# Side work of a pipelined attention kernel moved to other tiles, and row scaling moved from GpSimd to VectorE

**Trace summary.** One profiled execution on the slowest core, in us unless ns is written; L12 is line 12 of the kernel. 1 busy time (PEld: TensorE's weight loads), 2 busy tenths in 40 slices (PEclk: granted clock), 3 DMA queues, 4 the chain that ended last, 5 costly groups with the idle time before them and its releaser, 6 DMA issues.

```text
span 2728.8 us, 70483 instructions
## 1 busy us (share of the span) xinstructions
PE 2510.2 (92%) x21633; PEld 2275.8 (83%) x21634; DVE 1566.6 (57%) x5115; ACT 1658.2 (61%) x4906; POOL 1697.2 (62%) x2063
## 2 busy tenths in 40 slices
PE   1799999999999999999999999919999999999998
PEld 1688888888888888888888889818888888888887
DVE  4576777777677777777777775552333333333332
ACT  1677777777787777877777777743333333333333
POOL 5667777777777777777777775434444444444444
PEclk9899999999999999999999999969999999999999
DMA  2111111111111111111111110082222222222222
GB/s 62 34 27 26 30 28 30 32 25 35 26 30 28 31 29 27 34 27 31 27 32 28 24 26 15 19 263 35 38 36 36 36 37 37 35 36 37 37 37 29
DMA packets 124203, 101.73 MB, mean 37 GB/s; under 512 B 48309, under 2 KB 113013, under 8 KB 123826
## 3 DMA queue, kind: packets, MB, share of 16 engines
q0 software_dynamic: 41856, 41.42, 9.2%
q1 hardware_dynamic: 82098, 57.12, 8.6%
HBM read 59.15 MB, written 39.05 MB: 36 GB/s over the span
## 4 chain that ended last, share of the span: by engine, by line
PE 66%; ACT 12%; DVE 9%; issue 6%; POOL 5%; DMA 2%; ACTq 0%; POOLq 0%; SPq 0%; DVEq 0%
PE bank L1146 18%; PE bank L1001 11%; PE bank L1012 10%; PE bank L1162 10%; PE bank L1026 5%; ACT prob L829 4%; PE bank L1036 3%; PE bank L1155 3%; PE bank L979 3%; ACT qh L824 2%; ACT wz L835 2%; DVE parts L1236 2%; POOL n L684 2%; ACT pT L843 2%; DVE qh L1273 2%
## 5 line engine op out<-in xcount | busy, mean ns | idle before, releaser
L1001 PE MATMUL bank<-kT,qh 128*120 128x262 f32 x4320 | 738.5, 301 | 8.0 <-DVE qh L1273 8.0
L1012 PE MATMUL bank<-wz,prob 121*88 121x120 f32 x5184 | 686.4, 268 | 38.4 <-ACT wz L835 33.4
L1012 PEld LDWEIGHTS bank<-wz,prob 121*88 121x88 f32 x5184 | 589.1, 158 | 72.6 <-ACT wz L835 71.4
L1001 PEld LDWEIGHTS bank<-kT,qh 128*120 128x120 f32 x4320 | 573.6, 185 | 42.8 <-issue 42.6
L843 ACT ACTIVATE pT<-bank 88x360 f32<-88x360 f32 (+1 forms) x864 | 400.6, 464 | 322.8 <-PE bank L1012 321.0
L1297 DVE TENSOR_REDUCE nmax<-bank 120x1 f32<-120x262 f32 x864 | 367.3, 425 | 329.0 <-PE bank L1001 320.6
L923 ACT ACTIVATE sg<-bank 128x256 f32<-128x256 f32 x414 | 158.6, 383 | 522.6 <-PE bank L1146 522.6
L1146 PE MATMUL bank<-wgu,x_hi 128*128 x1242 | 465.1, 429 | 1.4 <-DVE x_lo L1519 1.4
L647 POOL TENSOR_TENSOR q_full<-qs,late 128x840 f32<-128x840 f32 (+1 forms) x256 | 401.3, 1589 | 74.6 <-DVE qh L1273 45.6
L829 ACT ACTIVATE prob<-bank,nmax 120x262 f32<-120x262 f32 x864 | 406.4, 470 | 44.4 <-DVE nmax L1297 43.1
L756 POOL DMA_INDIRECT out<-yo,to_row x138 | 220.9, 1601 | 332.6 <-DVE yo L1532 295.3
(11 more groups left out here) (171 smaller groups left out, 3492.4 us busy)
## 6 DMA issues: line engine op xcount, KB each, us to landing
xr<-x SPq DMA_DIRECT2D x32, 281.2 KB
wgu<-WgT SPq DMA_DIRECT2D x8, 768.0 KB, 12.3
wgu<-WuT SPq DMA_DIRECT2D x8, 768.0 KB, 14.5
wd<-WdT SPq DMA_DIRECT2D x1, 4608.0 KB, 29.0
x_in<-xs SPq DMA_DIRECT2D x32, 133.4 KB
x_res<-xs SPq DMA_DIRECT2D x32, 132.0 KB
out<-hres SPq DMA_DIRECT2D x32, 132.0 KB
n_rows<-n SPq DMA_DIRECT2D x32, 132.0 KB
```

The costliest lines, as they stand in the source:

```text
L1001: ins = pe.matmul(score_bank(r)[0:ROWS, 0:KEEP], qh[:, q, ROWS * r:ROWS * r + ROWS], kT[:, (4 * odd + k) * KEEP:(4 * odd + k + 1) * KEEP], ...
L1012: ins = pe.matmul(turned_bank(b, r)[0:TILE, H * n * t:H * n * (t + 1)].rearrange("p (h q) -> p h q", h=H), prob[0:ROWS + 1, (b * RT + r) % ...
```

**Old kernel.**

| what | before |
|---|---|
| TensorE, matmul busy in the span | 2510.2 us (92%) |
| ScalarE busy | 1658.2 us (61%) |
| VectorE busy | 1566.6 us (57%) |
| GpSimd busy | 1697.2 us (62%) |
| first scores on the chain that ended last, at | 75.02 us |
| ScalarE query copy L824, mean, 100 to 1550 us | 873 ns, 218 times |
| VectorE query remainder L1273, mean, same stretch | 1068 ns, 218 times |
| VectorE row operations of 88 x 192 (L1323), mean, same stretch | 340 ns |
| GpSimd waiting for the residual's rows (L664), same stretch | 104.9 us in 26 waits |

**Task.**

```python
# 1. keep the 262 best of 375 rows in each batch
xn = layernorm(x) * gamma + beta
_, idx = top_k(xn @ w + b, 262)
h = take_along_axis(x, idx)                       # 32 x 262 x 192
# 2. talking-heads attention, 12 heads of 16
q, k, v = split(layernorm(h) @ w_qkv + b_qkv)     # q times 16 ** -0.5
a = einsum('bhnd,bhmd->bhnm', q, k)
a = softmax(einsum('bhnm,hg->bgnm', a, w_l) + b_l)
a = einsum('bhnm,hg->bgnm', a, w_w) + b_w
h = h + (a @ v) @ w_proj + b_proj
# 3. eight experts, the best two of each row
n2 = layernorm(h)
top2, weights = softmax(top_k(n2 @ router_w.T, 2))
h = h + sum over experts of weight * (silu(n2 @ Wg.T) * (n2 @ Wu.T)) @ Wd.T
```

**Modification.**

- The tiles of side work move. q's copies go from tiles 11, 12, 15, 16, 25, 26, 0, 7 (remainders one tile later) to 7, 9, 19, 20, 3, 3, 5, 5 (remainders at 9, 12, 20, 21, 5, 7, 9, 9). Dot products go from tile 5 to tile 3, and the ranking from three tiles of two counts to five tiles of single counts, the last with two.
- The mixing stands four tiles behind the scores, with six buffers of probabilities in place of five and five mixing matrices in place of four.
- The scaled query has three buffers in place of two. GpSimd scales the fourth group of a batch, and adds the residual's bias, at the start of its next round; slot numbers are sent a round later, in two parts.
- The rows of the first norm (hn) and of the second (n2) are made on VectorE, in tiles 19 and 17; before, GpSimd made them.
- Lead-in: constants are filled later, each ranked batch is scattered before the next is scored, and the bias rows of qh are written before the first transpose.

```diff
-P_RING = 5
-Z_RING = 4
+P_RING = 6
+Z_RING = 5
-LAG_T = 3
+LAG_T = 4
+Q_RING = 3
...
-        PROJ, N2T, ROUTE, POS = 8, 16, 18, 23
-        HN, HNT, QQ, KK, VV = 0, 1, 3, 5, 10
-        AV = (19, 4)
-        VALUES_OUT = (23, 7)
-        STATS, MEANS, DOTS, WIDE, TURN, RANK = 3, 4, 5, 10, 11, (14, 15, 18)
-        FIRST_HALVES = {1: 1, 2: 5, 3: 8}
+        PROJ, N2T, ROUTE, POS = 9, 18, 20, 24
+        HN, HNT, QQ, KK, VV = 19, 1, 3, 5, 11
+        AV = (19, 5)
+        VALUES_OUT = (23, 8)
+        STATS, MEANS, DOTS, WIDE, TURN, RANK = 1, 2, 3, 11, 13, (14, 15, 16, 17, 18, 18)
...
-        HALF_SLOTS = {(0, 0): 11, (0, 1): 12, (1, 0): 15, (1, 1): 16, (2, 0): 25, (2, 1): 26, (3, 0): RT, (3, 1): RT + 7}
-        assert all(HALF_SLOTS[g, j] >= min(RT, GT * (g + 1)) for g in range(NG) for j in range(2))
-        def halves(b, r, behind, nxt, this, prev):
-            own = [(b, g, j) for (g, j), at in HALF_SLOTS.items() if at + behind == r + RT and this and prev]
-            own += [(b, g, j) for g, at in FIRST_HALVES.items() for j in range(2) if at + behind == r and this and not prev]
-            return own + [(b + 1, g, j) for (g, j), at in HALF_SLOTS.items() if at + behind == r and nxt]
+        HALF_SLOTS = {(0, 0): (7, 9), (0, 1): (9, 12), (1, 0): (19, 20), (1, 1): (20, 21),
+                      (2, 0): (RT + 3, RT + 5), (2, 1): (RT + 3, RT + 7), (3, 0): (RT + 5, RT + 9), (3, 1): (RT + 5, RT + 9)}
+        FIRST_HALVES = {1: (1, 2), 2: (5, 6), 3: (6, 7)}
+        assert all(HALF_SLOTS[g, j][0] >= min(RT, GT * (g + 1)) for g in range(NG) for j in range(2))
+        def halves(b, r, step, nxt, this, prev):
+            own = [(b, g, j) for (g, j), at in HALF_SLOTS.items() if at[step] == r + RT and this and prev]
+            own += [(b, g, j) for g, at in FIRST_HALVES.items() for j in range(2) if at[step] == r and this and not prev]
+            return own + [(b + 1, g, j) for (g, j), at in HALF_SLOTS.items() if at[step] == r and nxt]
...
-            for s in range(AHEAD):
-                sel_score(s)
-            scatter(0)
+            sel_score(0)
             ch.link(pool.memset(qs[:], 0.0))
             ch.link(pool.memset(zsum[:], 1.0))
             ch.link(pool.memset(rz[:], 1.0))
-            ch.link(pool.memset(hres[:], 0.0))
-            ch.link(pool.memset(n2[:], 0.0))
-            ch.link(pool.memset(lg[:], 0.0))
+            scatter(0)
+            pool.sem_inc(prep_ready, 1)
+            for s in range(1, AHEAD):
+                sel_score(s)
             scatter(1)
-            ch.link(pool.memset(ones[:], 1.0))
-            ch.link(pool.affine_select(out=upper[:], in_=ones[0:TILE, 0:TILE], compare_op=ALU.is_gt, fill=0.0,
-                                       base=0, pattern=[[1, TILE]], channel_multiplier=-1))
-            ch.link(pool.iota(iota8[:], pattern=[[0, 3], [1, E]], base=0, channel_multiplier=0,
-                              allow_small_or_imprecise_dtypes=True))
-            ch.link(pool.memset(valid[:], 1.0))
-            ch.link(pool.affine_select(out=valid[:], in_=valid[:], compare_op=ALU.is_gt, fill=0.0, base=KEEP,
-                                       pattern=[[-TILE, 3], [0, E]], channel_multiplier=-1))
-            ch.link(pool.iota(run[:], pattern=[[REGION, E]], base=0, channel_multiplier=0,
-                              allow_small_or_imprecise_dtypes=True))
-            ch.link(pool.iota(idc[:], pattern=[[TILE, 3]], base=0, channel_multiplier=1,
-                              allow_small_or_imprecise_dtypes=True))
-            pool.sem_inc(prep_ready, 1)
-            scatter(2)
+            def route_consts():
...
-            def hn_make(b):
-                wait(pool, hnT_psum, b)
-                wait_apart(pool, x_in_loaded, 32 * b + 32, pool_passed)
-                for t in range(3):
-                    n = SIZES[t]
-                    for to, of in ((slice(0, C), slice(0, C)), (slice(C, DUP), slice(CA, C))):
-                        ins = pool.tensor_scalar(hn[0:n, t, to], x_in[0:n, t, of], x_in[0:n, t, C:C + 1], x_in[0:n, t, C + 1:C + 2],
-                                                 ALU.subtract, ALU.mult)
-                ins.then_inc(hn_ready, 1)
-                pool.wait_ge(hn_ready, b + 1)
...
                 k = b * NG + g
-                wait(pool, qh_lo, 2 * (k - 1))
+                wait(pool, qh_lo, 2 * (k - Q_RING + 1))
...
-                c.link(pool.tensor_tensor(rb[:], rb[:], ra[:], ALU.add))
-                wait(pool, n2T_psum, b)
-                wait_apart(pool, n_stored, 64 * b + 64, pool_passed)
-                for t in range(3):
-                    ins = pool.tensor_scalar(n2[:, t, :], hres[:, t, :], mv2[:, t, 0:1], rb[:, t:t + 1], ALU.subtract, ALU.mult)
-                ins.then_inc(n2_ready, 1)
-                pool.wait_ge(n2_ready, b + 1)
...
             def body(b, odd, prev, this, nxt, nxt2):
+                sent = b >= 2
+                if sent:
+                    pool.wait_ge(slots_ready, b - 1)
+                if prev and this:
+                    q_scaled(b, 3)
+                if prev:
+                    residual(b - 1)
+                if sent:
+                    send_ids(b - 2, 0, 2)
                 if nxt:
                     pool.wait_ge(qs_ready, b + 2)
                     q_scaled(b + 1, 0)
-                    k_again(b + 1, 1 - odd)
                 if b + AHEAD < B:
                     sel_score(b + AHEAD)
                 if nxt:
+                    k_again(b + 1, 1 - odd)
                     q_scaled(b + 1, 1)
                 if prev:
                     normalize(b - 1)
                 if nxt:
                     q_scaled(b + 1, 2)
-                if this:
-                    residual(b)
-                if nxt:
-                    q_scaled(b + 1, 3)
-                if nxt2:
-                    hn_make(b + 2)
                 if b + AHEAD < B:
                     scatter(b + AHEAD)
-                if prev:
-                    if b == 1:
-                        pool.wait_ge(ids_zeroed, 16 * (BLANKS + 2))
-                    send_ids(b - 1)
-            hn_make(0)
+                if sent:
+                    send_ids(b - 2, 2, 4)
+                if b == 1:
+                    pool.wait_ge(ids_zeroed, 16 * (BLANKS + 2))
             pool.wait_ge(w_loaded, 32)
             pool.wait_ge(qs_ready, 1)
             q_scaled(0, 0)
             k_again(0, 0)
             q_scaled(0, 1)
-            hn_make(1)
+            scatter(2)
             for g in range(2, NG):
                 q_scaled(0, g)
+            route_consts()
             later_consts()
             batches_ahead(pool, body)
+            send_ids(B - 1, 0, 6)
...
-            hnT_out(0)
-            q_out(0)
-            k_out(0, 0)
             for row in BL_ROWS:
                 ins = nc.scalar.activation(qh[row:row + 1, 3, :].rearrange("p (r h q) -> p r h q", r=RT, h=H),
                                            blr[row:row + 1, :].unsqueeze(1).unsqueeze(3).to_broadcast([1, RT, H, QT]), ACT.Copy)
             ins.then_inc(bl_hi, 1)
+            hnT_out(0)
+            q_out(0)
+            k_out(0, 0)
...
-            dve.memset(prob[:], 0.0)
-            dve.memset(qh[CB:CA, 3, :].bitcast(F32), 0.0)
-            ch = Chain(dve, dve_prep, 0)
-            ch.mark(dve.memset(kT[CB:CA, :].bitcast(F32), 0.0))
-            ch.sync()
-            dve.memset(prob[96:128, :, 0:KEEP], 1.0)
-            for parity in range(2):
-                at = (4 * parity + 3) * KEEP
-                for row in BL_ROWS:
-                    ins = dve.memset(kT[row:row + 1, at:at + KEEP].bitcast(F32), 1.0)
-            ins.then_inc(prep_ready, 1)
+            ch.mark(dve.memset(prob[:], 0.0))
...
+            def hn_make(b):
+                wait(dve, hnT_psum, b)
+                dve.wait_ge(x_in_loaded, 32 * b + 32)
+                for t in range(3):
+                    n = SIZES[t]
+                    for to, of in ((slice(0, C), slice(0, C)), (slice(C, DUP), slice(CA, C))):
+                        ins = dve.tensor_scalar(hn[0:n, t, to], x_in[0:n, t, of], x_in[0:n, t, C:C + 1], x_in[0:n, t, C + 1:C + 2],
+                                                ALU.subtract, ALU.mult)
+                ins.then_inc(hn_ready, 1)
...
+            def n2_out(b):
+                dve.wait_ge(rb_ready, b + 1)
+                wait(dve, n2T_psum, b)
+                dve.wait_ge(n_stored, 64 * b + 64)
+                for t in range(3):
+                    ins = dve.tensor_scalar(n2[:, t, :], hres[:, t, :], mv2[:, t, 0:1], rb[:, t:t + 1], ALU.subtract, ALU.mult)
+                ins.then_inc(n2_ready, 1)
...
-                    if b + AHEAD < B and r in RANK:
-                        rank(b + AHEAD, RANK.index(r), VALUES)
+                    for i, at in enumerate(RANK):
+                        if b + AHEAD < B and r == at:
+                            (count_above, count_equal)[i % 2](b + AHEAD, i // 2, VALUES)
```

(126 more changed lines are left out.)

**Effect.** The edit cost 2.2% of the run time.

The kernel after the change takes 2791.32 us (median of 4 runs, 2785.83 to 2796.39) against 2730.65 us before (also 4 runs): 1.0222 times as long, 95% interval 1.0191 to 1.0253. It is 61 us slower where 74 us faster was forecast.

The account below looks back on a forecast made before the run. No engine was taken as full; TensorE's busy time was stretched by others pacing short tiles. Gains of 64 us in the batches and 12 in the lead-in, less 1 to 2 for the drain, gave 2,657 us, range 2,600 to 2,720.

Parts of the forecast that it names:

- GpSimd's round was read as freed time: GpSimd in each batch: it loses two row groups, 8.7 us a batch, and its 3.9 us wait for the residual.
- The rival that was named: Attention batches: busier VectorE delays row maxima behind clustered blocks, costing 1 us a batch net, about 2,755 us; slower given 0.11.
- A fall of 2 us a batch: Attention's 32 batches: query copies in long tiles, earlier dot products, split ranking and longer lag cut the period, 64 us.
- The estimate of TensorE's own work: Attention batch: scores, mixing, value steps, projections, norms and routing make 48 to 49 us of a 53.7 us period.
- Another engine paces the short tiles: Short attention tiles: the missing 5 us a batch lie there, with ScalarE's eight query copies of 0.87 us mostly in them.
- the block of dot products: VectorE in each attention batch: a 4.84 us block behind which kT and the projection wait, part of the missing 5 us.
- Attention was put at about 1,580 us: Share of the whole span given to attention, where the change was said to act besides the lead-in.
- The lead-in: Before the first scores at 75.02 us: bias rows leave the chain, hn queues less; about 12 us net gained.
- The drain: After the last batch: it gains a tile, costing 1 to 2 us.
- the experts: The stretch after attention: predicted not to change.
- VectorE's new rows: Norm rows taken from GpSimd: about 3 us a batch more on VectorE, which goes from 73% to 79% busy.

**Why the prediction was wrong.**

**The main cause: a send of slot numbers that VectorE waits for.** The kernel after the change sends four of a batch's six sets of slot numbers a round later, behind the scatter of ranked rows, and VectorE may not write the next batch's weights (tile 25) into their single buffer until all six have landed. The scatter can't begin before the ranking ends in tile 18; GpSimd waits for that 5 us a batch (126.2 us in 25 waits) with the four sends behind it in its list. In one round of the trace, three scatters and four sends then take GpSimd from 941.8 to 953.0 us, and the last lands at about 959.0; VectorE is ready at 953.0. It stands there 6.7 us a batch (161.8 us in 24 batches), row maxima stop, TensorE idles 3.7 us in that round, until VectorE has freed a bank for the next batch's transposes, and comes back at a granted clock of 0.52. With a second buffer for the slot numbers and nothing else altered, the time falls from 1.0222 to 0.9516 of the kernel before (2591.98 us); with the four sends put ahead of the scatter, to 0.9535. The stretch of 32 batches is 1766.4 us with the wait and 1567.7 without: 198.7 us, 6.2 us a batch.

That the wait shows in one place and costs in the next is seen tile by tile. The numbers are median us from one tile's first score matmul to the next one's, for the tiles that begin between 500 and 1100 us, some ten to twelve batches, worked out from TensorE's timeline:

```
tile            1     2     3     4  ...   11    15    16    17    18
before        2.06  1.28  4.08  2.08     1.50  1.89  1.72  1.23  3.30
after         7.38  2.28  3.33  1.15     3.98  1.23  1.23  1.23  2.12
two buffers   1.71  1.23  2.64  1.16     2.64  1.23  1.23  1.23  2.12
```

Tile 1 takes 5.7 us more than with two buffers, tiles 2 and 3 (lower clock) 1.7, tile 11 another 1.3, where in most of these batches v's product waits for the residual sum. All other tiles agree within 0.05 us. These 8.7 us are above the 6.2 of all 32 batches, which last from 48.4 to 60.0 us each. (Between kernels tiles 2 to 18 hold different side work, since the change moves it: the values start in tile 4 before and in tile 5 after, the projection in 8 and 9.)

**The step that failed: GpSimd's round was read as freed time.** The prediction (2,657 us, range 2,600 to 2,720) took 8.7 us of row work and 3.9 us of waiting off GpSimd in each batch and counted nothing for the order of what stayed, although the sends a round later were in the diff. Rows of the kernel before would have warned of it: a scatter or a send took 1.27 or 1.25 us on GpSimd with some 0.3 us between issues, so the last of seven in a row starts some 9.4 us after the first, and a send landed 4.6 us after its start at the median (7.6 at most, 100 to 1550 us): an estimated 14 to 17 us from the end of the ranking. From the start of tile 18 to that of tile 25 the kernel before needs 14.5 us (sum of the tiles' medians), and less in a faster loop. So no slack was left, though the full price doesn't come out of these rows: in the round above the path took 18.1 us (940.87 to 958.94), with scatters of 1.2 to 1.7 us, 0.9 us before the first of them and 7.35 us to the last landing, and VectorE was ready after 12.1. The Trainium skill says why the GpSimd rows alone don't show the end: in Perfetto Trace Analysis, section DMA Instruction — SWDGE (GPSIMD), the recorded end of such a DMA is that of its descriptors and not of its data. The trace after the change agrees: the last send's record ends at 953.0 us, 6 us before VectorE is released.

**The rival that was named came near, and for another reason.** It gave about 2,755 us, since VectorE would delay the row maxima behind its clustered blocks. Maxima were delayed, but by a wait: with the wait gone and the blocks all in place the batches run in 49.2 us.

**The gain had the right sign, and twice the forecast size.** A fall of 2 us a batch, 64 us in all, was forecast for copies in long tiles, earlier dot products and split ranking. Without the wait the 32 batches take 1567.7 us for 1698.6: 131 us, 4.1 a batch. The estimate of TensorE's own work, 48 to 49 us, was good, and nearly all of the gap to it closed; the forecast assumed that less than half would. Of the 4.1 us some 2.3 are idle time of TensorE (24.4 us of 500 before, 2.9 with two buffers); what took the rest out of its busy time, the higher clock (0.99 to 1.00) apart, isn't shown.

**Two of its reasons held only in part.** "Another engine paces the short tiles": before the change tiles 25, 26 and 0, with a query copy each, take 1.23 us at the median, as plain tiles do after. The price comes later: between 500 and 1000 us TensorE waits 9.6 us for the scaled mixing matrix, 6.1 for the transposed rows and 4.4 for the second norm's copy, 20.1 us in some nine batches, in tiles 1, 3, 15 and 18. With two buffers for the slot numbers none of the three rows is left. Tile 15, a short one, takes 1.89 us: in one batch ScalarE works without a break from 483.8 to 489.7 us, two query copies among it, and TensorE waits 0.44 us there for the mixing matrix behind them. That the copies caused all of these waits was not isolated. And the block of dot products, 4.84 us long where it stood on the chain, cost TensorE nothing in most batches: the projection's tile, which follows it, takes 4.10 us at the median before and 4.09 after. In 10 of 26 batches (the fourth to the 29th) the three dot products took 5.0 to 5.1 us in sum, and just there the projection's tile took 0.7 us longer; in the others, with 3.6 us or less, it did not. That is 0.3 us a batch.

**The small terms.** Attention was put at about 1,580 us, but the 32 batches took 1698.6; the forecast's sum doesn't use that figure. The lead-in gave 10.8 us where 12 were forecast (first scores at 64.2 for 75.0), in part by luck: both pieces of bias rows on ScalarE left the chain, but VectorE's, which was to leave it too, is still on it (3.53 us for 3.69). The drain cost 7.6 where 1 to 2 were forecast (1.1 with two buffers), and the experts stayed (884.0 and 883.5). VectorE's new rows (100 to 1550 us) took 53.1 us in 26 batches and 23.8 in 25, 3.0 us a batch as forecast. GpSimd's busy time fell by 186 us, 5.8 a batch and not 8.7, in part since its query scaling rose from 401.3 to 454.5 us. The longer lag is worth nothing: with the sends ahead of the scatter and a lag of three tiles in place of four the kernel took 2597.93 us for 2597.68.

**What to carry to other kernels.**

When a DMA is moved later in an engine's order, look up who waits for its landing and price the whole path: what it now stands behind, its issues, its landing, against the time of the waiter. In a loop whose engines run in order, one such wait on a helper stops everything behind it, and TensorE can come back from the stop at a lower granted clock, here 0.52. A gain that fails to appear can stand complete behind one new wait: compare the rows of waits of both traces, and look for a releaser that has no row before. The longest row need not be the cost: GpSimd's wait for slot numbers was the longest after the change (227.4 us), and it still measured 206.6 us once the loss was gone.

**What the runs showed of the hardware that was not expected.**

VectorE's operations on two SBUF tiles were held while GpSimd worked. VectorE and GpSimd before the change, then with two buffers (timeline: start, length, operation):
```profile
...
944.96 4.00 DVE L1236 SCALAR_TENSOR_TENSOR parts<-xr,gw 125x192 f32<-125x192 f32 x1
...
949.46 0.41 DVE L1236 SCALAR_TENSOR_TENSOR parts<-xr,gw 125x192 f32<-125x192 f32 x1
...
944.03 1.43 POOL L694 DMA_INDIRECT who<-who_out,slot_u  x1 [0.30 <-issue]
945.48 3.24 POOL L647 TENSOR_TENSOR q_full<-qs,late 128x840 f32<-128x840 f32 x2
```
```profile
...
957.36 0.40 DVE L1228 SCALAR_TENSOR_TENSOR parts<-xr,gw 125x192 f32<-125x192 f32 x1
...
961.50 3.38 DVE L1279 TENSOR_TENSOR qh<-q_full,qh 128x840 fp32r<-128x840 f32 x1
...
960.75 3.24 POOL L642 TENSOR_TENSOR q_full<-qs,late 128x840 f32<-128x840 f32 x2
...
```
The first dot product takes 4.00 us, until GpSimd's query scaling ends, and its like 0.41 us; after the change no scaling meets the dot products, and their mean falls from 1295 to 408 ns. A query remainder meets it instead and takes 3.38 us, and the remainders' mean rises from 1068 to 1322 ns (1225 with two buffers). The Trainium skill, SBUF — State Buffer, section SBUF: two separate sides, calls the port pair of the two engines an exclusive lock held for a whole instruction, for a VectorE operation with two SBUF inputs against a GpSimd one that reads SBUF, and gives it to the one that starts first. The lengths agree; the order not plainly, since the dot product is recorded 0.52 us before the scaling, while GpSimd was still on a send.

After the change, a stop of 3.7 us of TensorE is followed by a granted clock of 0.52 for 2.6 us and 0.85 for 3 us. Before the change a shorter gap in tile 18 (0.64 us of idle time in 969 to 972 us) was followed by 0.63 in the next 3 us.
